# All sixteen fold units ahead of the slots, in a gated attention and expert block

**Profile.** The page is one execution under the profiler, slowest core; times in us unless marked ns, Lnnn a source line. Parts: engine busy times, 40 slices in busy tenths (PEclk is TensorE's granted clock), DMA queues, the critical chain, the costliest instruction groups (busy, mean ns, idle before and its releaser), DMA issues.

```text
span 222.6 us, 5328 instructions
## 1 busy us (share of the span) xinstructions
PE 204.7 (92%) x1546; PEld 143.7 (65%) x1546; DVE 164.1 (74%) x521; ACT 112.9 (51%) x174; POOL 155.8 (70%) x203
## 2 busy tenths in 40 slices
PE   1999989999999999879799999999999999989960
PEld 1985434444444445768699888989988887546640
DVE  1699587988899989795886767767677876586740
ACT  2265595877778777816333443333435334345510
POOL 2348958989999876795968877878688700337773
PEclk9999999999999999999999999999999999999996
DMA  6999999990000320010024142131400224554221
GB/s 172 372 311 343 324 283 317 304 273 17 0 0 0 97 91 0 3 60 2 7 92 120 32 138 76 66 118 34 128 28 25 74 72 111 144 159 163 93 86 38
DMA packets 24180, 26.57 MB, mean 119 GB/s; under 512 B 2630, under 2 KB 22562, under 8 KB 24164
## 3 DMA queue, kind: packets, MB, share of 16 engines
q1 hardware_dynamic: 22212, 21.88, 33.4%
q0 software_dynamic: 1680, 4.22, 5.3%
q10 hardware_dynamic: 272, 0.26, 0.4%
HBM read 12.65 MB, written 13.76 MB: 119 GB/s over the span
## 4 chain that ended last, share of the span: by engine, by line
PE 71%; POOL 10%; DVE 9%; ACT 4%; issue 2%; DMA 2%; POOLq 1%; SPq 0%; DVEq 0%; ACTq 0%
PE ps L1115 26%; PE ps L1032 20%; PE ps L1091 9%; PE ps L1238 6%; POOL cT_hi L389 3%; PE ps L1216 2%; DVE smax L717 2%; POOL p_lo L393 2%; DMA xr<-in_x_dram 2%; ACT prob L534 2%; PE ps L1229 2%; PE ps L1125 2%; POOL cT_lo L391 1%; PE ps L1019 1%; PE ps L1135 1%
## 5 line engine op out<-in xcount | busy, mean ns | idle before, releaser
L1115 PE MATMUL ps<-cT_hi,p_hi 128*128 128x256 f16 x208 | 56.2, 272 | 2.4 <-POOL p_lo L393 1.4
L1115 PE MATMUL ps<-cT_hi,p_lo 128*128 128x256 f16 x194 | 52.8, 272 | 0.0
L1115 PE MATMUL ps<-cT_lo,p_hi 128*128 128x256 f16 x194 | 52.8, 272 | 0.0
L490 POOL DMA_INDIRECT out_dram<-p_lo x19 | 18.9, 995 | 22.5 <-DVE p_lo L945 17.4
L534 ACT ACTIVATE prob<-ps,nbias 128x2048 f32<-128x2048 f32 (+1 forms) x13 | 25.6, 1967 | 16.2 <-DVE nbias L720 12.7
L469 POOL TENSOR_SCALAR stage<-stage 128x512 f32<-128x512 f32 x16 | 23.8, 1490 | 13.0 <-ACT p_hi L554 8.5
L717 DVE TENSOR_REDUCE smax<-ps 128x2048 f32 (+2 forms) x12 | 27.5, 2292 | 5.2 <-PE ps L1032 5.1
L1032 PE MATMUL ps<-yT_hi,cT_hi 128*128 128x512 f16 (+1 forms) x104 | 28.7, 379 | 1.4 <-ACT prob L534 1.0
L1032 PE MATMUL ps<-yT_lo,cT_hi 128*128 128x512 f16 (+1 forms) x104 | 28.6, 379 | 0.0
L1032 PE MATMUL ps<-yT_hi,cT_lo 128*128 128x512 f16 (+1 forms) x104 | 28.6, 379 | 0.0
L537 ACT ACTIVATE p_hi<-prob 128x2048 f32 (+2 forms) x13 | 24.8, 1911 | 1.3
(11 more groups left out here) (175 smaller groups left out, 456.0 us busy)
## 6 DMA issues: line engine op xcount, KB each, us to landing
sorted_rows<-empty SPq DMA_DIRECT2D x4, 2201.5 KB, 21.8
stage<-in_L_ffn_expert_w_t_dram SPq DMA_DIRECT2D x8, 512.0 KB, 4.1
p_lo<-sorted_rows SPq DMA_DIRECT2D x19, 129.5 KB, 2.1
xr<-in_x_dram SPq DMA_DIRECT2D x3, 512.0 KB, 6.6
ctx<-in_ctx_dram SPq DMA_DIRECT2D x1, 1536.0 KB
stage<-in_ctx_t_dram SPq DMA_DIRECT2D x1, 768.0 KB, 8.6
stage<-in_ctx_t_dram SPq DMA_DIRECT2D x1, 577.0 KB, 9.5
xr<-in_x_dram SPq DMA_DIRECT2D x2, 256.0 KB, 4.1
```

The source lines that it names most:

```text
L490: nc.gpsimd.indirect_dma_start(out_rows, bass.IndirectOffsetOnAxis(ap=srt_id[:, s, R_ID:R_ID + 1], axis=0), srt[:, s, 0:D], None, bounds_c ...
L1115: ins = nc.tensor.matmul(ps[:, C_BANKS[b], 0:D], left[0:right.shape[0], j, bass.ds(i * P, P)], right, start=j == 0 and m == 0, stop=j == N ...
```

**Timings so far.**

| what | value |
|---|---|
| median of three runs | 224.46 us (224.42 to 224.57) |
| the profiled execution | 224.36 us, span 222.6 us |
| granted TensorE clock, mean | 0.99 |
| TensorE matmul (PE) busy | 204.7 us (92%) |
| VectorE (DVE) busy | 164.1 us (74%) |
| GpSimd (POOL) busy | 155.8 us (70%) |
| ScalarE (ACT) busy | 112.9 us (51%) |
| end of fold unit 12 on the chain of waits | 184.47 us |
| GpSimd's scatters of slots 0, 1, 2, 3 start at | 189.79, 193.03, 197.38, 198.95 us |
| its scatters of slots 17 and 18 start at | 217.17, 218.46 us |
| products of slot 18 end on TensorE | 215.35 us |

**Computes.**

```python
# x (1, 2048, 256), ctx (1, 1601, 256), float32; 8 experts
q = layernorm(x)
a = softmax(einsum('bed,btd->bet', ctx, q), axis=-1)     # over the 2048 rows
x = x + tanh(g_xattn) * einsum('bet,bed->btd', a, ctx)
y = layernorm(x)
idx = argmax(y @ gate_w + gate_b, axis=-1)               # one expert for each row
sel = (y @ expert_w[idx]) + expert_b[idx]                # (256 -> 512)
out = x + tanh(g_ffn) * (sel @ out_w + out_b)            # (512 -> 256)
```

**Change tried.** The order of the four engines' work is changed: the mixed slots no longer stand between fold units 13, 14 and 15 on TensorE, ScalarE and VectorE; all sixteen units come first. Slots keep their order, the mixed ones ahead of the plain ones (the list `turns` is 0 to 18). TensorE waits for all copies of all fold units before the first product of a slot, and loads the expert numbers ahead of that wait. The first slots' transposes and normalisations stand one fold unit later than before. The semaphore of the first four slot rows is merged with that of the others.

```diff
@@ -274,7 +274,10 @@
             return src, [t[:, :, 2 * n * P:2 * (n + 1) * P] for t in (yT_hi, yT_lo)]
 
         NG = NT // 2
-        FIRST = NU - 4
+
+        turns = list(range(NP, NSL))
+        for g in range(NP):
+            turns.insert(g, g)
 
         def weights(n, part):
 
...
@@ -332,11 +335,11 @@
                 sp.dma_start(bias2[h:h + 1, :].rearrange("a (e o) -> a e o", e=NE),
                              bias_hl[:, h, :]).then_inc(bias_spread, 16)
 
-            sp.wait_ge(middle_row_ready, 1)
+            sp.wait_ge(slot_row_ready, 1)
             sp.wait_ge(sorted_out, 16 * NT)
-            for s in range(NSL):
+            for s in turns:
                 if s == NP:
-                    sp.wait_ge(slot_row_ready, 1)
+                    sp.wait_ge(slot_row_ready, 2)
                 row = nc.sync.value_load(slot_row[0:1, s:s + 1], min_val=0, max_val=EMPTY0)
                 sp.dma_start(srt[:, s, :], sorted_rows[bass.ds(row, P), :]).then_inc(slot_loaded[s], 16)
             sp.wait_ge(out_stored, 16 * NSL)
...
@@ -616,22 +620,17 @@
             for n in range(3):
                 fold_hi_copy(n)
             y2T_out(NT - 1, 1)
-            for n in range(3, FIRST):
+            for n in range(3, NU - 2):
                 fold_hi_copy(n)
             slot_norm(0)
-            fold_hi_copy(FIRST)
+            fold_hi_copy(NU - 2)
             slot_hi(0)
             slot_norm(2)
-            fold_hi_copy(FIRST + 1)
-            slot_hi(1)
-            fold_hi_copy(FIRST + 2)
-            slot_hi(2)
-            slot_norm(4)
-            fold_hi_copy(FIRST + 3)
-            for s in range(3, NSL):
-                slot_hi(s)
-                if s % 2 == 0 and s + 2 < NSL:
-                    slot_norm(s + 2)
+            fold_hi_copy(NU - 1)
+            for n in range(1, NSL):
+                slot_hi(n)
+                if n % 2 and n + 3 < NSL:
+                    slot_norm(n + 3)
 
         @block.vector
         def _(dve):
...
@@ -979,28 +979,21 @@
             fold_lo_part(3)
             fold_lo_part(4)
             route()
-            for n in range(11, FIRST):
+            for n in range(11, NU - 2):
                 fold_lo_part(n)
             slot_norm(1)
-            fold_lo_part(FIRST)
+            fold_lo_part(NU - 2)
             slot_lo(0)
             slot_norm(3)
-            fold_lo_part(FIRST + 1)
+            fold_lo_part(NU - 1)
             slot_lo(1)
-            slot_sum(0)
-            fold_lo_part(FIRST + 2)
-            slot_lo(2)
-            slot_norm(5)
-            slot_sum(1)
-            fold_lo_part(FIRST + 3)
-            slot_lo(3)
-            for s in range(4, NSL):
-                slot_lo(s)
-                slot_sum(s - 2)
-                if s % 2 == 0 and s + 3 < NSL:
-                    slot_norm(s + 3)
-            for s in range(NSL - 2, NSL):
-                slot_sum(s)
+            for n in range(2, NSL):
+                slot_lo(n)
+                slot_sum(n - 2)
+                if n % 2 == 0 and n + 3 < NSL:
+                    slot_norm(n + 3)
+            for n in range(NSL - 2, NSL):
+                slot_sum(n)
 
         @block.tensor
         def _(pe):
...
@@ -1205,69 +1198,57 @@
             fold_products(5)
             ranks(NT - 1)
             counts()
-            for n in range(6, FIRST + 1):
+            for n in range(6, NU - 2):
                 fold_products(n)
 
-            def slot_transposes(s):
-                pe.wait_ge(z_dve if s % 2 else z_act, s // 2 + 1)
-                if s >= 2:
-                    pe.wait_ge(zT_lo_done, s - 1)
+            def slot_transposes(n):
+                pe.wait_ge(z_dve if n % 2 else z_act, n // 2 + 1)
+                if n >= 2:
+                    pe.wait_ge(zT_lo_done, n - 1)
                 for k in range(KD):
-                    ins = nc.tensor.transpose(ps[:, T_BANKS[s % 2], k * P:(k + 1) * P], y2[:, s % 4, k * P:(k + 1) * P], ident[:, :])
+                    ins = nc.tensor.transpose(ps[:, T_BANKS[n % 2], k * P:(k + 1) * P], y2[:, n % 4, k * P:(k + 1) * P], ident[:, :])
                 ins.then_inc(zT_ready, 1)
 
-            def slot_columns(s):
-                if s < NP:
-                    return slice(2 * s * O, 2 * (s + 1) * O)
-                r = s - NP
+            def slot_columns(n):
+                if turns[n] < NP:
+                    return slice(2 * turns[n] * O, 2 * (turns[n] + 1) * O)
+                r = turns[n] - NP
                 return bass.ds(((ids[r // GROUP] >> (ID_BITS * (r % GROUP))) & (NE - 1)) * O, O)
 
-            def slot_bias(s):
-                if s >= 2:
-                    pe.wait_ge(o_done, s - 1)
-                w = 2 * O if s < NP else O
-                nc.tensor.matmul(ps[:, O_BANKS[s % 2], 0:w], ones16[0:2, :], bias2[:, slot_columns(s)], start=True, stop=False)
-
-            def slot_products(s):
-                w = 2 * O if s < NP else O
-                columns = slot_columns(s)
-                pe.wait_ge(zT_lo_done, s + 1)
+            def slot_bias(n):
+                if n >= 2:
+                    pe.wait_ge(o_done, n - 1)
+                w = 2 * O if turns[n] < NP else O
+                nc.tensor.matmul(ps[:, O_BANKS[n % 2], 0:w], ones16[0:2, :], bias2[:, slot_columns(n)], start=True, stop=False)
+
+            def slot_products(n):
+                w = 2 * O if turns[n] < NP else O
+                columns = slot_columns(n)
+                pe.wait_ge(zT_lo_done, n + 1)
                 m = 0
                 for k in range(KD):
                     for part, other in ((0, fold_hi), (0, fold_lo), (1, fold_hi)):
-                        ins = nc.tensor.matmul(ps[:, O_BANKS[s % 2], 0:w], y2T[:, s % 4, part, k, :], other[:, k, columns],
+                        ins = nc.tensor.matmul(ps[:, O_BANKS[n % 2], 0:w], y2T[:, n % 4, part, k, :], other[:, k, columns],
                                                start=False, stop=m == 3 * KD - 1)
                         m += 1
                 ins.then_inc(o_ready, 1)
 
-            def middle_products(s):
-                pe.wait_ge(fold_hi_done, 2 * KD * (s + 1))
-                pe.wait_ge(fold_lo_done, 2 * KD * (s + 1))
-                slot_bias(s)
-                slot_products(s)
-
             slot_transposes(0)
-            fold_products(FIRST + 1)
+            fold_products(NU - 2)
             slot_transposes(1)
-            pe.wait_ge(bias_spread, 32)
-            middle_products(0)
-            fold_products(FIRST + 2)
-            slot_transposes(2)
-            middle_products(1)
-            fold_products(FIRST + 3)
-            slot_transposes(3)
-            middle_products(2)
-            slot_transposes(4)
+            fold_products(NU - 1)
             pe.wait_ge(slot_ids_ready, 1)
             ids = [nc.tensor.value_load(slot_ids[0:1, g:g + 1], min_val=0, max_val=(1 << ID_BITS * GROUP) - 1)
                    for g in range(WORDS)]
-            slot_transposes(5)
-            middle_products(3)
-            for s in range(NP, NSL):
-                slot_bias(s)
-                if s + 2 < NSL:
-                    slot_transposes(s + 2)
-                slot_products(s)
+            pe.wait_ge(bias_spread, 32)
+            pe.wait_ge(fold_hi_done, NU)
+            pe.wait_ge(fold_lo_done, NU)
+            for n in range(NSL):
+                slot_bias(n)
+                if n + 2 < NSL:
+                    slot_transposes(n + 2)
+                slot_products(n)
+
 
 
 # ---- launch: one core; inputs and outputs as the reference has them ----
...
```

More of the change, by code:

```diff
@@ L258, in bass_flamingo_gated_block @@
         rank_ready, place_added, place_masked, place_ready = sems("rank_ready place_added place_masked place_ready")
-        counts_ready, route_step, slot_ids_ready, middle_row_ready, slot_row_ready, share_ready = sems(
-            "counts_ready route_step slot_ids_ready middle_row_ready slot_row_ready share_ready")
+        counts_ready, route_step, slot_ids_ready, slot_row_ready, share_ready = sems(
+            "counts_ready route_step slot_ids_ready slot_row_ready share_ready")
         z_act, z_dve, zT_ready, zT_hi_done, zT_lo_done, o_ready, o_half, o_done = sems(
@@ L486, in _ @@
                 scatter(i)
-            for s in range(NSL):
-                pool.wait_ge(o_done, s + 1)
+            for n, s in enumerate(turns):
+                pool.wait_ge(o_done, n + 1)
                 nc.gpsimd.indirect_dma_start(out_rows, bass.IndirectOffsetOnAxis(ap=srt_id[:, s, R_ID:R_ID + 1], axis=0),
@@ L578, in norm2, with slot_norm, slot_hi @@
                                      scale=row[:, R_RS:R_RS + 1]).then_inc(y2_ready, 1)
-            def slot_norm(s):
+            def slot_norm(n):
+                s = turns[n]
                 act.wait_ge(slot_loaded[s], 16)
-                if s >= 4:
-                    act.wait_ge(zT_ready, s - 3)
```

(32 more changed lines are left out.)

**Forecast.** Bound: TensorE nearly gapless up to slot 3, then GpSimd's scatters in line. Two exposed waits, folds and mixed slots moved slot 3's sum from 198.17 to 199.74 us; 224.46 + 1.57 = 226.0 us, range 225.4 to 226.5.

**Effect.** Run time went up by 0.94%.

The changed kernel takes 226.51 us (median of four runs, 226.44 to 226.60) against 224.44 us before: 2.07 us slower, a ratio of 1.0094 with a 95% interval of 1.0081 to 1.0106. That is the forecast direction (226.0 us, range 225.4 to 226.5), and 0.01 us above the range.

The account below looks back on a forecast made before the run.

Parts of the forecast that it names:

- two waits on TensorE: Ahead of slot 0's transposes and ahead of the first bias product: each about 1.05 us, exposed once mixed slots leave the folds.
- GpSimd's line of fifteen more scatters: Behind slot 3's sum: scatters of 1.29 us each pass the 1.57 us on whole, 224.46 to 226.0 us.
- the sum up to slot 3: TensorE from fold 12's end at 184.47: folds, transposes, two waits, four mixed slots, two sums; ends 199.74 against 198.17 us.
- The second wait: TensorE ahead of the first bias product, waiting for both copies of unit 15: about 1.05 us, from 189.89 to 190.94.
- The first wait: TensorE ahead of slot 0's transposes, behind ScalarE's copy of unit 13 and normalisation: about 1.05 us, from 185.78 to 186.83.
- VectorE's backlog at slots 2 and 3: VectorE at slots 2 and 3: the backlog goes away; already counted in the sum, no size of its own.
- The strongest case against the forecast: First wait and unit 15's copies hidden on TensorE: slot 3 summed at 197.6, end 223.9 us; faster by over 0.2%: 4%.

**Why the prediction was right in direction and too small.**

The forecast was 226.0 us with a range up to 226.5, and 226.51 us were measured. The main cause of the measured 2.07 us is two waits on TensorE that the old order did not have in the open, and the runs show it: with slot 0 normalised one fold copy earlier the kernel took 225.35 us, with each mixed slot waiting for its own fold units alone 225.31 us, and with both 224.21 us, against 226.51 us with the change and 224.44 to 224.54 us for the kernel before beside them.

- **The folds lose the cover of the mixed slots between them, and two waits come into the open.** The waits are right, the reason only for the second. The first stands ahead of the transposes of slot 0: ScalarE normalises that slot only behind its copy of unit 13, and the wait took 1.03 us (forecast 1.05, for a copy, the normalisation, an overlap of 0.1 and a handover; the copy started at 185.89 us and lasted 0.47, the normalisation started at 186.26). It is not lost cover: the new order moves the transposes of slot 0 back by one fold unit and its normalisation by two, from ahead of the copy of unit 12, where it had ended 0.15 us before the transposes began, to behind the copy of unit 13. With the normalisation one copy earlier, so that both are moved by one, the wait is gone. The second stands ahead of the first bias product, which now needs the copies of unit 15 although slot 0 reads units 0 to 3 alone; it took 1.16 us (forecast 1.05). Here the cover is what was lost: in the old order TensorE had a mixed slot's products to do while unit 13, 14 or 15 was copied.
- **The difference at slot 3's sum is passed whole down GpSimd's line of fifteen more scatters.** Right in effect. The sum of slot 3 ends 2.20 us later (200.37 against 198.17 us), the last scatter starts 2.17 us later, and the two profiled executions differ by 2.17 us (226.53 against 224.36), the medians by 2.07. With slot 5 multiplied twice, 0.87 us more by the rows of a plain slot, the kernel took 227.09 us, 0.58 more; with slot 17 multiplied twice it took 226.57 us, no more than its spread. So the end hangs on the head of the line. Its steps of 1.29 us (one of the fifteen took 1.40) are slower than TensorE's 1.23 us for each plain slot, so the line can't catch up: from sum to scatter it is 1.09 us at slot 5, 1.83 at slot 16, and 2.55 at slot 18, as the last two slots have no transposes beside them and their sums come faster still. How near the head is to TensorE's pace was seen only when the scatter of slot 4 was left out: the kernel took 0.46 us less (226.05 us) and not 1.29, since the next scatter then waited for its own sum.
- **The step that failed: the size of the sum up to slot 3.** It put the end of slot 3's sum at 199.74 us, 1.57 us later than before, and it came at 200.37, 2.20 later. (Of these 0.63 us the time shows 0.51, 226.51 against 226.0, as the medians lie 0.10 us closer than the profiled executions.) Of the 0.63 us, 0.22 are the first pair of transposes, taken as 0.22 us from a stretch without gaps; behind a wait it takes 0.44 on the chain. Another 0.22 are the four mixed slots, taken as 1.94 us each from the old order (transposes, bias product, products); in the new one the transposes stand between the bias product and the products, and a slot takes 0.32 + 0.37 + 1.29 = 1.98 us, the first 0.37 + 0.37 + 1.29 = 2.03. The second wait was 0.11 short, because 0.14 us lie between the end of the last copy and the bias product, where 0.03 had been allowed. And fold 13 ended 0.09 us later in the profiled execution. The first wait was 0.02 shorter than forecast. The terms are small and nearly all to one side: what follows a wait had been priced from rows in which nothing waited, and the mixed slots from an order of transposes and bias product that the new kernel doesn't have.
- **VectorE's backlog at slots 2 and 3 goes away.** Right, and it is the one saving that the rows show: slot 3's first sum starts 0.04 us behind its products (199.37 against 199.33 us), where it started 0.6 us behind them before. It is why the last scatter moves by 2.2 us while the products of slot 3 end about 2.7 us later (199.33 us against 196.6 before, by the ends of its matmuls). With both waits removed the kernel is 0.25 us faster than the one before (ratio 0.9988, 0.9979 to 0.9998), 0.13 of it in the start of the last scatter; that this comes from the backlog is read from the rows, and no run tests it by itself.
- **The strongest case against the forecast**, both waits hidden, was given 223.9 us. The kernel that hides them, with the normalisation one copy earlier and each mixed slot waiting for its own units, took 224.21 us; the changed kernel as written doesn't.

On the transposes behind a wait, the Trainium skill, TensorE: Matmul & The Clock Gate, "Part 2: What happens when you issue a matmul", says that in a stream the drain of one matmul overlaps the fill of the next, and that an isolated one pays for it. The trace agrees in kind: 0.44 us for the pair behind a gap, 0.22 us without one. Of the 0.22 between them, 0.16 is that in the stream the transposes start 0.16 us ahead of the end that the profile gives the matmul before them (188.49 against 188.65 us), and 0.06 that the next fold starts 0.28 us behind them and not 0.22 (the granted clock is 1.00, 2.4 GHz, from 184.56 to 199 us in the traces of both kernels).

On the 0.14 us, the Trainium skill, Perfetto Trace Analysis, "Per-engine timelines", says that the time a semaphore update needs to become visible to all engines lies outside the profiled window of an instruction. The trace has room for such a time: both copies of unit 15 have ended by 191.2 us, and the bias product starts at 191.35. It does not show that this fills the 0.14 us: behind ScalarE's normalisation the transposes started within 0.05 us (186.85 and 186.90), and with both waits removed the bias product still starts 0.07 us behind the last fold. What makes up the 0.14 us stays open.

**What to carry to other kernels.**

When independent work between a producer and its consumer is moved away, price the whole path that it covered (here copy, copy, handover, and the slower restart), and ask of each wait whether it could be for less: waiting for all sixteen units, where the first reader needs four, cost 1.2 us. When a consumer is moved back by one place, move its producer by one and not by two: the normalisation behind one copy too many on ScalarE cost 1.16 us. Where a queue behind the busiest engine is slower for each item than that engine (1.29 against 1.23 us here), the end is the start of the queue plus its length: time lost ahead of its head counted in full here, 0.87 us just behind the head counted as 0.58, and the same time lost at the last slot but one didn't count.

**What the runs showed that was not expected.**

- The releaser that the chain names can be wrong. It put the first gap down to VectorE's low copy of unit 13, which ended within 0.03 us of ScalarE's normalisation of slot 0. The transposes have no wait for that copy in the program, their weight load's row names the normalisation, and moving the normalisation alone took the gap away and 1.16 us off the time.
- A pair of float32 transposes of 128 x 128 takes 0.22 us on the chain between two folds, 0.37 us between a bias product and slot products, and 0.44 us behind a gap. The six products behind the transposes take 1.29 us where six behind a bias product take 1.40, so most of the difference only moves between neighbours, and 0.04 us for each mixed slot stays.
- A scatter of 128 rows held GpSimd for 0.98 us in most cases (up to 1.10). It started 0.80 us after its sum where GpSimd was idle, and 0.30 us after the end of the scatter before it where GpSimd was not; in a line only the 0.30 shows.
